# Three scale groups instead of two, and a new order of work on ScalarE and GpSimd, in the feed-forward stage of a decoder layer

## The diff under test

VectorE: the second group of scales is split in two, tiles 8 to 11 (at tile 1) and 12 to 15 (at tile 6, with the last `x2_max`). TensorE and ScalarE: the reciprocals of tiles 8 to 11 are turned at tile 6, those of 12 to 15 at tile 9. ScalarE: in each tile `square`, `round_h` and `cut_h` now come ahead of the cross-attention norms, and the first pair of these moves from tile 1 to tile 0. GpSimd: `round_x` and `cut_x` come ahead of `bias_acc` and `root_h`.

```diff
@@ tensor
-                if t == 7:
+                if t == 6:
                     turn_recips(pe, 2)
+                if t == 9:
                     turn_recips(pe, 3)
...
-        PARTS = ((0, TILES // 2), (TILES // 2, TILES))
+        PARTS = ((0, 8), (8, 12), (12, 16))
...
         def take_recips(act, j):
-            act.wait_ge(s["r_turned"], j // 2 * 2 + 2)
+            act.wait_ge(s["r_turned"], max(j, 1) + 1)
@@ vector
                 if t == 1:
                     tail["x2_max"](B - 3)
+                    scales(dve, 1)
...
-                if t == 5:
+                if t == 6:
                     tail["x2_max"](B - 1)
-                    scales(dve, 1)
+                    scales(dve, 2)
@@ scalar
                 if live(t):
                     gelu(t, 0)
                     gelu(t, 1)
-                if t == 1:
+                    square(t)
+                if t == 0:
+                    tail["round_o"]()
+                if live(t - 1):
+                    round_h(t - 1)
+                    cut_h(t - 1)
+                if t == 0:
                     tail["scale_y"](B - 2)
                     tail["late_norm"](B - 3)
...
-                if t == 7:
+                if t == 6:
                     take_recips(act, 2)
+                if t == 9:
                     take_recips(act, 3)
-                if live(t):
-                    square(t)
-                if t == 0:
-                    tail["round_o"]()
-                if live(t - 1):
-                    round_h(t - 1)
-                    cut_h(t - 1)
@@ gpsimd
             for t in range(0, TILES + 3):
+                if live(t + 3):
+                    round_x(pool, t + 3)
+                    cut_x(pool, t + 3)
                 if live(t):
                     bias_acc(t)
                     root_h(t)
-                if live(t + 3):
-                    round_x(pool, t + 3)
-                    cut_x(pool, t + 3)
```

## What the kernel has to compute

```python
def activation_quant(x):
    scale = 127.0 / jnp.clip(jnp.max(jnp.abs(x), axis=-1, keepdims=True), EPS, None)
    return jnp.clip(jnp.round(x * scale), -128.0, 127.0) / scale
def bitlinear(x, w, b):
    xq = activation_quant(x); wq = weight_quant(w)
    return jnp.einsum('bsd,fd->bsf', xq, wq) + b
...
    h = bitlinear(x, w1, b1)                 # x: (8, 256, 512), h: (8, 256, 2048)
    h = jax.nn.gelu(h, approximate=False)
    h = layernorm(h, gamma, beta)
    return bitlinear(h, w2, b2)
...
x = _layernorm(x + self_attention(x)); x = _layernorm(x + cross_attention(x, ctx, mask))
x = _layernorm(x + feed_forward(x))
```

## Baseline

| what | us |
|---|---|
| median of 3 runs (1479.35 to 1481.49) | 1480.26 |
| the profiled execution: its own time, its span | 1481.49, 1479.4 |
| busy over the span: PE, DVE, ACT, POOL | 1397.4, 1210.3, 808.1, 668.1 |
| feed-forward stage: first GELU starts, span ends | 1285.21, 1479.4 |
| VectorE, one later tile (`norm_h` starts at 1388.42, next at 1398.21) | 9.79 |
| VectorE, one of the last tiles (`norm_h` starts at 1446.56, next at 1455.71) | 9.15 |
| ScalarE, `square`, `round_h`, `cut_h` and the next tile's GELU in a row (1326.80 to 1335.08) | 8.28 |

### Profiler output for the unedited kernel

One profiled execution on the slowest core, in us unless ns is written; L12 is line 12 of the kernel. 1 busy time (PEld: TensorE's weight loads), 2 busy tenths in 40 slices (PEclk: granted clock), 3 DMA queues, 4 the chain that ended last, 5 costly groups with the idle time before them and its releaser, 6 DMA issues.

```text
span 1479.4 us, 25466 instructions
## 1 busy us (share of the span) xinstructions
PE 1397.4 (94%) x8610; PEld 1097.0 (74%) x8610; DVE 1210.3 (82%) x1982; ACT 808.1 (55%) x1813; POOL 668.1 (45%) x760
## 2 busy tenths in 40 slices
PE   8999999999999999999999999978999999887895
PEld 6888888888888888888888888767777777432232
DVE  6888887888888888887888888744778889889996
ACT  6344544445444544454455555544555555686884
POOL 6534334335334343433432524261244443577774
PEclk9999999999999999999999999999999999998898
DMA  7301101011010110021112111140000003223443
GB/s 270 115 16 42 59 1 43 30 42 43 29 43 15 42 57 15 15 72 44 29 64 74 50 43 44 59 133 15 16 16 16 14 14 115 75 39 75 100 86 89
DMA packets 73477, 79.95 MB, mean 54 GB/s; under 512 B 46102, under 2 KB 46614, under 8 KB 72988
## 3 DMA queue, kind: packets, MB, share of 16 engines
q1 hardware_dynamic: 73372, 78.73, 17.4%
HBM read 59.83 MB, written 8.40 MB: 46 GB/s over the span
## 4 chain that ended last, share of the span: by engine, by line
PE 54%; DVE 30%; issue 10%; ACT 2%; POOL 2%; DMA 1%; DVEq 1%; POOLq 0%; SPq 0%; ACTq 0%
PE psum L344 10%; PE psum L346 9%; PE psum L345 9%; DVE rope_b L543 6%; PE psum L993 4%; PE psum L995 4%; PE psum L994 4%; DVE total_e L556 3%; DVE p L552 3%; PE psum L388 3%; DVE acc L586 3%; DVE s L524 2%; PE psum L1061 2%; PE psum L409 2%; DVE hn L1750 2%
## 5 line engine op out<-in xcount | busy, mean ns | idle before, releaser
L776 POOL TENSOR_TENSOR qk<-rope_a,rope_b 128x512 f32<-128x512 f32 x128 | 176.8, 1381 | 552.0 <-DVE rope_b L543 552.0
L344 PE MATMUL psum<-x_hi,w_hi 128*128 128x512 f32 x512 | 210.8, 412 | 0.8 <-DVE x_lo L484 0.8
L346 PE MATMUL psum<-x_hi,w_lo 128*128 128x512 f32 x512 | 202.1, 395 | 0.0
L345 PE MATMUL psum<-x_lo,w_hi 128*128 128x512 f32 x512 | 201.2, 393 | 0.0
L543 DVE SCALAR_TENSOR_TENSOR rope_b<-psum,qk_bias,sin 64x512 f32<-64x512 f32 x256 | 192.0, 750 | 3.7
L642 ACT ACTIVATE e<-s 128x384 f32<-128x384 f32 x128 | 66.3, 518 | 230.0 <-DVE s L524 230.0
L524 DVE SCALAR_TENSOR_TENSOR s<-psum,tri 128x384 f32<-128x384 f32 x128 | 70.7, 553 | 120.4 <-PE psum L388 120.4
L344 PE MATMUL psum<-w_hi,x_hi 128*128 128x256 f32 x512 | 147.5, 288 | 1.2 <-DVE v L566 1.2
L345 PE MATMUL psum<-w_lo,x_hi 128*128 128x256 f32 x512 | 144.7, 283 | 0.0
L346 PE MATMUL psum<-w_hi,x_lo 128*128 128x256 f32 x512 | 144.6, 282 | 0.0
L656 ACT ACTIVATE e<-p 128x128 f32<-128x128 f32 x128 | 39.3, 307 | 187.5 <-DVE p L552 187.5
(11 more groups left out here) (190 smaller groups left out, 3794.9 us busy)
## 6 DMA issues: line engine op xcount, KB each, us to landing
stage<-w_self_dram SPq DMA_DIRECT2D x64, 256.0 KB, 2.9
w_raw<-w_ffn_dram SPq DMA_DIRECT2D x32, 512.0 KB, 3.6
acc<-x_dram SPq DMA_DIRECT2D x4, 1024.0 KB, 6.3
w_signs<-w_sign SPq DMA_DIRECT2D x16, 256.0 KB, 2.1
c_raw<-ctxT_dram SPq DMA_DIRECT2D x8, 512.0 KB, 3.5
xstage<-w_cross_dram SPq DMA_DIRECT2D x16, 256.0 KB, 3.0
w<-w_signs SPq DMA_DIRECT2D x2, 2048.0 KB, 11.6
out_dram<-yb SPq DMA_DIRECT2D x16, 256.0 KB, 2.1
```

Of the source, the lines that this page charges most:

```text
L344: pe.matmul(ps, ah, bh, start=n == 0, stop=False)
L345: pe.matmul(ps, ah, bl, start=False, stop=False)
L346: last = pe.matmul(ps, al, bh, start=False, stop=n == len(pairs) - 1)
L776: nc.gpsimd.tensor_tensor(qk[:, k % 2, which, :], rope_a[:, which, :], rope_b[:, which, :], ALU.add).then_inc(qk_ready, 1)
```

## Expected

VectorE was taken to bound the changed stage. Scales +2, late GELUs +5, shrinking idles -4 and GpSimd's later root +2 were summed to +5, so 1485 us, range 1477 to 1490; slower 0.58, faster 0.22, same 0.2.

## Timing with the edit

Run time went up by 0.53%.

The changed kernel takes 1489.79 us (median of 4 runs, 1488.54 to 1490.41) against 1480.88 us of the kernel before, 8.9 us or 0.6% more. Over eight executions of the changed kernel (1486.92 to 1490.41) the ratio is 1.0053, 95% interval 1.0039 to 1.0067, which is about 7.8 us: it is slower. The profiled execution of the changed kernel took 1488.55 us and has a span of 1486.6 us. One of the ten executions of the kernel with ScalarE's order put back, further down, ran at a granted TensorE clock of 0.84 where all others have 0.98 and took 1556.81 us; its ratio leaves that one out, and its median without it is 1483.34 us.

The account below looks back on a forecast made before the run.

Parts of the forecast that it names:

- Late GELUs: ScalarE's norms now stand between `cut_h` and the next GELU: tile 4's GELU about 3 us late, tile 1's about 2, together +5.
- Idle time that shrinks: VectorE's three idles of 1.03, 2.03 and 1.39 us before its last tile shrink in return: about -4 us.
- +5 and -4: On ScalarE and VectorE: +5 us for GELUs coming late at tiles 1 and 4, -4 for VectorE's three idles shrinking.
- The third group of scales: On VectorE, a group of nine tiny instructions takes 2.3 us; three groups instead of two cost about +2 us.
- GpSimd's order, forecast 2 us: Rounding first pushes `bias_acc` into `scale_gamma`; the root comes some 0.3 us late per tile for about six tiles, +2.
- the other side: Faster, chance 0.22: rounding away from `norm_h` brings later tiles from 9.8 to 9.2 us, seven giving back 4; 1474 us.

## Afterwards

### Why the prediction was right in direction and short in size

The prediction was 1485 us, 5 us slower, within 1477 to 1490; measured were 1489.8 us, 8.9 us slower (ratio over eight executions 1.0053, interval 1.0039 to 1.0067), at the upper end of the range.

**Main cause: ScalarE's new order.** It frees each tile's sum of squares from the cross-attention norms in front of it, but puts those norms right ahead of the next GELU, and the GELU is what VectorE waits for. In the changed kernel VectorE waits 2.4 us for the GELU of tile 1 and 3.8 us for that of tile 4. With ScalarE's order alone put back both waits are gone and the kernel takes 1483.7 us, 6.1 us less. Counted to the last tile's `norm_h`, in one profiled execution of each kernel, the three scale groups alone cost 0.9 us, GpSimd's order on top of them 1.4, ScalarE's order on top of both 6.5, together 8.9. In the other sequence the shares are much the same: ScalarE's order on the groups alone costs 6.7, GpSimd's order on top 1.3. The 6.5 us split by tiles into 2.3 at tile 1, 3.0 at tile 4 (the 3.8 us wait less 0.8 that the instructions around it ran faster) and 1.1 at tile 6. The 1.1 us at tile 6 are a near tie and not shown to be ScalarE's doing: GpSimd's bias add starts 0.04 us after VectorE's `norm_h` with ScalarE's order either way, but in the changed kernel `norm_h` is held (3.45 us instead of 2.34) and with the order put back the bias add is (3.42 us instead of 1.26). Without it ScalarE's order costs 5.4 us; in the other sequence the tie falls to GpSimd's order.

**Late GELUs, forecast 2 us at tile 1 and 3 at tile 4: right in place and nearly in size.** The chain of square, round, cut, norms and GELU was read from the profile before as 12.9 us against 9.8 of VectorE's tile, and the waits came at the tiles named, at 2.4 and 3.8 us. At tile 4 the chain came as forecast. At tile 1 the size has some luck in it: 1.84 us of ScalarE's delay there are a wait for GpSimd's root, which runs beside `norm_h` at 2.75 us instead of 0.69, and the prediction had no such wait.

**Idle time that shrinks, forecast -4 us in return for ScalarE's new order: the step that failed.** The three waits of the kernel before (1.0, 2.0 and 1.4 us) did disappear, but not by that order. With the three scale groups alone, ScalarE's order as before, 1.2 us at tile 3 and 0.2 are left of the 4.4, since the new group fills the first two waits; and with ScalarE's order alone put back in the changed kernel none of the three returns. So, on top of the groups, there was at most about 1.4 us left for ScalarE's order to gain, where +5 and -4 had left it a cost of 1, and it costs 6.5. And new waits for GpSimd's root came, by GpSimd's new order: 1.3 us at tile 0, 1.1 at tile 5 and 0.5 at each of five later tiles, 4.8 in all; with that order alone put back there is none.

**The third group of scales, forecast 2 us: its price was too low, and luck hid it.** The price was taken from a group that ran undisturbed, 2.3 us. At tile 1 it ran into GpSimd's multiplications and additions of `finish_y` and took 6.2 us, and the last group 2.9; together 9.1 against 2.3 before. Other VectorE instructions ran less disturbed and gave back most of that, so VectorE's busy time to the last tile rose by 2.0 us, the forecast number for another reason. On the kernel before, where the groups alone did not meet `finish_y`, the new group took the 2.3 us of its forecast, and as it fills idle time the whole edit cost 0.9. That the collision lies on the path in the changed kernel is shown by moving the group alone to tile 3, where GpSimd waits: 1.6 us for the nine instructions, and 1483.7 us for the kernel.

**GpSimd's order, forecast 2 us: right in kind, 0.3 us per tile was too much.** The bias add does wait behind `scale_gamma` (3.30 us) and the root comes 0.48 us late. But `norm_h` runs 2.35 us instead of 2.68, without the rounding beside it, so a later tile takes 9.89 us against 9.79. The mechanism given for the other side, undisturbed `norm_h`, thus came true with 0.33 us of the 0.6 per tile that it was to give, and the wait took that back. With GpSimd's order alone put back the kernel took 1488.8 us, 1.0 less, which the intervals do not tell from nothing.

**The two large costs do not add.** Taking away the collision gives 6.1 us, taking away ScalarE's order gives 6.1 us, each with the 1.1 us of the near tie in it, and the whole loss is 8.9. With the scales at tile 3 they run while ScalarE's chain is what ends last, so they hide behind the late GELU; with the norms also put back at tile 3, that shelter is gone and `finish_y` meets the scales there (1485.2 us). And with ScalarE's order of before, the collision at tile 1 is mostly made up: `norm_h` of tile 1 is 5.4 us later than with the three groups alone, that of the last tile 1.4 us. A kernel with neither of the two, ScalarE's order of before and the scales at tile 3, was not tried, so what each costs without the other is not measured; if the other edits gain nothing, it is at most the rest of the loss, 2.4 us by the last tile for the collision and 3.3 for ScalarE's order.

### What to carry to other kernels

On an engine that works through its program in order, moving an operation behind its neighbours moves it ahead of the next tile's first operation: read from the trace which of the two the bottleneck engine waits for, and whether the operation sits in idle time now. The price of a chain of small instructions is not the sum of their undisturbed times; look at what GpSimd does at the place where they are to go. And when two delays run side by side, undo each alone and both before a share is given to either, and look tile by tile at where a gain arises: part of it can be a near tie that fell the other way.

### What the runs showed of the hardware

A VectorE instruction on four columns can take as long as GpSimd's whole-tile instruction beside it. In the changed kernel a tensor-scalar, a cast and two tensor-tensor instructions on 4 or 12 columns that took 0.16 to 0.20 us undisturbed took 1.10 to 1.22, each ending 0.01 to 0.04 us after a GpSimd instruction of 1.26 or 1.27 us, one after another; the reciprocals between them stayed at 0.18 and the maximum over 2048 columns at 2.29 in every tile. The other way round, GpSimd's 1.27 us add took 3.30 when `scale_gamma` had started first. Where `bias_acc` starts 0.04 us after `norm_h`, either of the two was held: `norm_h` in one of five kernels, at 3.45 us instead of 2.34, and `bias_acc` in four, at 3.42 instead of 1.26. The Trainium skill, "SBUF — State Buffer", section "Who interferes with whom", states that VectorE and GpSimd share a pair of ports, and that whichever issues first gets it for the whole instruction while the other fully blocks; it names copies, casts and tensor-scalar among those that can contend, tensor-tensor with two inputs in SBUF as one that does with GpSimd's reads, and the reduction as one that does not on this chip. The rows agree, with up to 1.22 us for the small instruction that loses and 2.29 us for the reduction.
